# Self attention behind a head-wise qubit product: one folded weight matrix, and new orders on all engines

## The chip, the cores and the metric

The kernel runs on one core of one Trainium2 chip. The metric is the device time of one execution in microseconds (us). TensorE's clock has two levels, 1.2 and 2.4 GHz; the granted clock in the profile is given as a share of the higher one.

## The reference

128 sequences of 32 tokens with 256 values each pass through a cross attention over 257 context rows, a self attention with a "qubit" term and a feed-forward part, and a mixture of 16 experts and a shared one, each with a residual. The change concerns the self attention, with 8 heads of 32 values and 8 qubit values for each head. Cut to what matters:

```python
Q = einsum('bsh,nhd->bnsd', x, Wq) + bq      # K and V likewise
qq = einsum('bnsd,ndq->bnsq', Q, Wc2q) + bc2q
kq = einsum('bnsd,ndq->bnsq', K, Wc2q) + bc2q
dots = einsum('bnsq,bntq->bnst', qq, kq)
fid = dots / maximum(norm(qq)[..., :, None] * norm(kq)[..., None, :], EPS_COS)
qw = fid * (1.0 + 0.1 * sin(fid * pi))
cw = einsum('bnsd,bntd->bnst', Q, K) / sqrt(HD)
probs = softmax(RATIO * qw + (1.0 - RATIO) * cw)
heads = einsum('bnst,bntd->bnsd', probs, V)
x1 = layernorm(x + heads @ Wo + bo, g1, beta1)
qm = (x1 @ W1 + b1) @ Wm + bm
out = layernorm(x1 + (qe(qm) @ Wqo + bqo) @ W2 + b2, g2, beta2)
```

Here x is the normalised input of the layer, and everything is in float32.

## The kernel before

The program has five stages, each a block of its own with a barrier behind it: `phase_attend` (cross attention), `phase_blocks` (self attention up to `qm`), `phase_qubits`, `phase_route` and `phase_experts`. The change is in `phase_blocks`, in the list of weights that SP loads beforehand, and in the host's layouts.

`phase_blocks` works on 256 tokens (a pair of tiles of 128, 8 sequences) in each of 16 iterations (`N2`). It is a software pipeline written out by hand: in iteration i an engine issues, in a fixed order, pieces of pair i, i - 1, i - 2, i - 3 and i - 4, and 4 more iterations (`LAST`) drain it. Nothing but that order and the semaphores decides when a piece runs. Buffers in SBUF are double mostly; each of the eight PSUM banks is shared by two or three kinds of pieces, and the semaphores say when a bank is free.

The way of one pair: TensorE transposes the cross attention's result (`turn_an`, L731) and multiplies it by `w_concat` (`attend`, L740, in two halves j). VectorE adds the residual and takes statistics (`residual` L1046, `statistics`), GpSimd makes the reciprocal deviation (`deviation1`, L676 and L678), VectorE normalises (`normalise` L1064) to the tile `a`, TensorE transposes it (`turn_a`, L748) and ScalarE copies it to `a_t`. From `a_t` come `queries` (L763), `keys` (L753) and `values` (L772), four matmuls of 256 columns each. ScalarE adds the biases and writes queries and keys to `qk`. `to_qubits` (L781) multiplies `qk` by `w_c2q`, whose 64 columns are 8 heads with 8 qubit values: two matmuls, with queries and keys side by side in 512 columns, the result in 64 partitions. ScalarE writes it out as `cq` and squared as `squares`. `norms` (L793) sums the squares by head: four matmuls with 8 columns. Roots, reciprocals and `spread_norms` (L811) lead to the factor of `fid`; `dots` (L805), in two halves of four heads, gives the products of the qubit values. `plain` (L824) gives the products of queries and keys, as 64 matmuls of 32x32 in four groups r of 16, each on its own 32 rows of the array. `finish`, `maxima`, `lessen`, `exp`, `totals`, `probabilities` and `turn_probs` are the softmax, `weigh` (L839, four groups b of 16 matmuls of 32x32) and `output` (L851) the attention's result, and `turn_v1` (L859) with `qubits` (L869) ends with `qm`. GpSimd also adds `beta2` to x1 (`residual_shifted`, tile `x1_b`, L696) and `bo` to a (`keep`, tile `a_bo`, L684).

Constant products of weights are made in the stage itself, once: `fold_in` (two of 8 products, L711) and `fold_shift` (8 products, L717) for `W1 @ Wm`, and `fold_back` (L723) for `Wqo @ W2`. A group of `plain`, `weigh` or `dots` that follows another of its kind waits until that one is done (`plain_sum`, `att_sum`, `dots_sum`).

## Time and profile before

| | us |
|---|---|
| median of 3 runs | 2084.21 (2081.43 to 2087.96) |
| the profiled execution | 2093.53 |
| its span, first to last instruction | 2091.7 |
| the self attention's stage in it, first matmul to last piece of VectorE | 430.6 to 810.6 |
| mean granted clock of TensorE over the span | 0.945 |

Times within the execution are counted from the start of the span. Busy times of an engine are sums of its instructions; TensorE's matmuls are pipelined and their ends are modelled, so what a piece costs is read from its start and the start of the next. A matmul in float32 shows as two records, so "x8" in a row of TensorE's timeline are four matmuls.

### The profile page before, as it was taken

How to read it: one execution, taken by the hardware profiler on the slowest of the kernel's cores; microseconds unless marked ns; L12 is line 12 of the kernel's file. 1: busy time of each engine (PE TensorE's matmuls, PEld its weight loads, DVE VectorE, ACT ScalarE, POOL GpSimd, SP SyncE). 2: the span in 40 equal slices, each digit the busy share in tenths (PEclk: the TensorE clock that was granted, in tenths of full speed). 3: DMA queues.
4: the chain of work that ended last, by engine and by line, in shares of the span. 5: the costliest groups of instructions: out<-in, count | busy, mean ns of one | idle time of the engine just before them, and what ended most of it. 6: DMA issues, size and time to landing. Idle time of an engine off the chain costs nothing.

```text
span 2091.7 us, 40789 instructions
## 1 busy us (share of the span) xinstructions
PE 1970.5 (94%) x15712; PEld 1513.8 (72%) x15712; DVE 1285.9 (61%) x3127; ACT 784.9 (38%) x1382; POOL 333.9 (16%) x617
## 2 busy tenths in 40 slices
PE   5889989889999996879999999999999999999998
PEld 3444444356777774558888888888888888888887
DVE  4777877736777765975555555555555555555554
ACT  2666666634555542432222222222222222222222
POOL 4545555211222211430000000000000000000000
PEclk9999999987999975559999999999999999999999
DMA  5554555110011001100000000000000000000002
GB/s 170 150 150 136 157 166 155 29 39 22 22 33 32 23 12 61 36 31 16 16 1 16 16 16 1 16 16 16 3 14 16 16 16 1 16 16 1 1 11 71
DMA packets 67951, 90.74 MB, mean 43 GB/s; under 512 B 10288, under 2 KB 44208, under 8 KB 67504
## 3 DMA queue, kind: packets, MB, share of 16 engines
q1 hardware_dynamic: 46256, 50.25, 8.2%
q10 hardware_dynamic: 21504, 37.88, 5.7%
q8 instruction: 127, 2.08, 0.4%
q14 instruction: 64, 0.52, 0.1%
HBM read 73.00 MB, written 14.73 MB: 42 GB/s over the span
## 4 chain that ended last, share of the span: by engine, by line
PE 55%; issue 0%; DVE 0%; DVEq 0%
PE y_ps L1635 19%; PE gate_ps L1620 18%; PE up_ps L1620 18%; DVE q_all L1702 0%; DVEq L1593 0%
## 5 line engine op out<-in xcount | busy, mean ns | idle before, releaser
L1660 ACT ACTIVATE silu<-gate_ps 128x512 f32<-128x512 f32 x272 | 162.4, 597 | 845.2 <-PE gate_ps L1620 845.2
L1686 DVE TENSOR_TENSOR h<-up_ps,silu 128x512 f32<-128x512 f32 x272 | 188.0, 691 | 453.5 <-PE up_ps L1620 453.5
L1635 PE MATMUL y_ps<-w_hi,h_hi 128*128 128x256 f32 x1088 | 307.6, 283 | 1.6 <-issue 1.6
L1635 PE MATMUL y_ps<-w_lo,h_hi 128*128 128x256 f32 x1088 | 307.4, 283 | 0.0
L1635 PE MATMUL y_ps<-w_hi,h_lo 128*128 128x256 f32 x1088 | 307.4, 282 | 0.0
L1702 DVE SCALAR_TENSOR_TENSOR q_all<-y_ps,comb_all,q_all 128x256 f32<-128x256 f32 x544 | 237.8, 478 | 73.1 <-PE y_ps L1635 72.2
L490 DVE TENSOR_REDUCE top<-s_ps 128x1 f32<-128x257 f32 x512 | 196.7, 414 | 80.9 <-PE s_ps L240 80.2
L1635 PEld LDWEIGHTS y_ps<-w_hi,h_hi 128*128 128x128 f32 x1088 | 207.7, 191 | 7.7 <-issue 1.8
L1635 PEld LDWEIGHTS y_ps<-w_lo,h_hi 128*128 128x128 f32 x1088 | 207.4, 191 | 6.7
L1635 PEld LDWEIGHTS y_ps<-w_hi,h_lo 128*128 128x128 f32 x1088 | 208.1, 191 | 0.0
L359 ACT ACTIVATE probs<-t_ps 128x512 f32<-128x512 f32 x256 | 153.7, 604 | 86.9 <-PE t_ps L249 80.8
L1693 DVE TENSOR_TENSOR h_lo<-h,h_hi 128x512 fp32r<-128x512 f32 x272 | 185.1, 681 | 0.0
L1620 PE MATMUL gate_ps<-c_hi,w_hi 128*128 128x512 f32 x544 | 170.7, 395 | 3.2 <-PEq L54 3.2
L1620 PE MATMUL gate_ps<-c_hi,w_lo 128*128 128x512 f32 x544 | 172.0, 398 | 0.0
L1620 PE MATMUL up_ps<-c_lo,w_hi 128*128 128x512 f32 x544 | 171.9, 398 | 0.0
L1620 PE MATMUL gate_ps<-c_lo,w_hi 128*128 128x512 f32 x544 | 171.6, 397 | 0.0
L1620 PE MATMUL up_ps<-c_hi,w_lo 128*128 128x512 f32 x544 | 171.4, 396 | 0.0
L1620 PE MATMUL up_ps<-c_hi,w_hi 128*128 128x512 f32 x544 | 169.6, 393 | 0.0
L1654 ACT CAST h_hi<-h 128x512 fp32r<-128x512 f32 x272 | 166.2, 611 | 1.0 <-DVE h L1686 1.0
L240 PEld LDWEIGHTS s_ps<-k_stack,q_stack 128*128 128x128 bf16 x512 | 42.0, 99 | 118.6 <-DVE top L490 86.8
L240 PE MATMUL s_ps<-k_stack,q_stack 128*128 128x257 bf16 x512 | 112.9, 282 | 15.2 <-DVE top L490 10.2
L1620 PEld LDWEIGHTS gate_ps<-c_lo,w_hi 128*128 128x128 f32 x544 | 103.1, 189 | 24.6
(216 smaller groups left out, 3129.4 us busy)
## 6 DMA issues: line engine op xcount, KB each, us to landing
ctx_sb<-in_ctx_t ACTq DMA_DIRECT2D x32, 1028.0 KB, 7.0
raw<-in_experts SPq DMA_DIRECT2D x17, 768.0 KB, 4.2
parts_scratch<-kv_parts SPq DMA_DIRECT2D x96, 64.5 KB
k_stack<-parts_scratch SPq DMA_DIRECT2D x64, 96.8 KB
x_sb<-in_x ACTq DMA_DIRECT2D x32, 128.0 KB, 2.9
x_c<-in_x SPq DMA_DIRECT2D x16, 256.0 KB, 2.9
x_scratch<-x_b SPq DMA_DIRECT2D x16, 256.0 KB, 2.2
x_f<-x_scratch SPq DMA_DIRECT2D x16, 256.0 KB, 2.7
```

The lines of the kernel that those rows point to most:

```text
L240: nc.tensor.matmul(s_ps[:, n % SB, 0:KEYS], q_stack[:, g % QR, b, 4 * blk:4 * blk + 4, :].rearrange("p h t -> p (h t)"), k_stack[:, g % KR ...
L359: nc.scalar.activation(probs[:, g % 2, b, c, :], t_ps[:, n % 2, :], ACT.Exp).then_inc(s["exp_out"], 1)
L490: nc.vector.tensor_reduce(top[:, b, blk:blk + 1], s_ps[:, n % SB, 0:KEYS], AX, ALU.max).then_inc(s["top_out"], 1)
L1620: mm = nc.tensor.matmul(ps[u % 2][:], wp[:, e % 2, which, k, inner], t[cp][:, k, span], start=(i == 0), stop=(i == len(terms) - 1))
L1635: mm = nc.tensor.matmul(y_ps[j % 2][:, c, :], hp[:, 2 * (j % 2) + half, P * c:P * (c + 1)], wp[:, e % 2, 2, half, :], start=(i == 0), stop ...
L1654: nc.scalar.copy(h_hi[:, u % 4], h[:, u % 2]).then_inc(s["hi_out"], 1)
L1660: nc.scalar.activation(silu[:, u % 2], gate_ps[u % 2][:], ACT.Silu).then_inc(s["silu_out"], 1)
L1686: nc.vector.tensor_tensor(h[:, u % 2], up_ps[u % 2][:], silu[:, u % 2], ALU.mult).then_inc(s["h_out"], 1)
L1693: nc.vector.tensor_tensor(h_lo[:, u % 4], h[:, u % 2], h_hi[:, u % 4].bitcast(F32), ALU.subtract).then_inc(s["lo_out"], 1)
L1702: nc.vector.scalar_tensor_tensor(t["y_all"][:, g, :], y_ps[j % 2][:, c, :], t["comb_all"][:, g, e:e + 1], t["y_all"][:, g, :], ALU.mult, A ...
```

## The change

- The host now gives `wq_t` and `wk_t` (the transposed query and key weights) and `w_c2q` twice side by side. The new `fold_bits` multiplies them in iteration 0 to `w_bits`, 256 rows with 128 columns (64 for the queries' qubit values, 64 for the keys'), and the bias to `b_bits`; VectorE's `bits_out` copies them out of PSUM.
- `to_qubits` multiplies `a_t` by `w_bits`: two matmuls of 256 columns, the result in 128 partitions. It no longer waits for `qk`. `cq` and `squares` have 128 partitions and 256 columns; `norms` is two matmuls with 16 columns (`mask16`).
- Every engine's order is new. Pairs of `plain`, `weigh` and `dots` groups, and the two halves of `attend`, stand together. `queries` come an iteration later than `keys`; `to_qubits`, `norms`, `spread_keys` and `finish` an iteration earlier. `fold_in` moves to iterations 1 and 2, `fold_shift` to 2. Some waits change with it.
- `wqo_t`, `w2` and `b2` are loaded by SP within `phase_blocks` instead of `phase_attend` (`late`).

TensorE, one iteration in the middle of the stage, before, from `turn_an` on (`x_k_ps` takes attend and keys, `vt_q_ps` queries, `c_dots_ps` the qubit values and dots, `n_ps` the norms):

```order
L731 MATMUL turn_ps<-ident,q_all 128x128 x4
L781 MATMUL c_dots_ps<-qk,w_c2q_c 64x512 x2
L839 MATMUL att_r_v_ps<-probs_t,v 32x32 x16
L740 MATMUL x_k_ps<-w_concat_c,an_t 128x256 x2
L839 MATMUL att_r_v_ps<-probs_t,v 32x32 x48
L740 MATMUL x_k_ps<-w_concat_c,an_t 128x256 x2
L824 MATMUL plain_ps<-qk 32x32 x16
L793 MATMUL n_ps<-mask,squares 128x8 x4
L851 MATMUL u_qm_ps<-wo_c,att_t 128x256 x4
```

And after:

```order
L739 MATMUL turn_ps<-ident,q_all 128x128 x4
L860 MATMUL att_r_v_ps<-probs_t,v 32x32 x32
L769 MATMUL vt_q_ps<-a_t,wq_self_c 128x256 x4
L748 MATMUL x_k_ps<-w_concat_c,an_t 128x256 x4
L830 MATMUL att_r_v_ps<-spread,same_c 128x512
L822 MATMUL c_dots_ps<-ck_blocks,cq 32x128 x16
L872 MATMUL u_qm_ps<-wo_c,att_t 128x256 x4
L845 MATMUL plain_ps<-qk 32x32 x32
L756 MATMUL turn_ps<-ident,a 128x128 x4
L880 MATMUL vt_q_ps<-ident,q_all 128x128 x4
L845 MATMUL plain_ps<-qk 32x32 x32
L802 MATMUL c_dots_ps<-a_t,w_bits 128x256 x2
```

The qubit product has gone to behind `turn_a` with half the columns, attend is whole, and small pieces stand in pairs.

VectorE, the same iteration, from the residual up to the normalised tile `a` that `turn_a` waits for, before and then after:

```order
L1046 TENSOR_TENSOR x<-x_k_ps,x_c 128x512
L1052 BN_STATS stats_c<-x 128x6 x2
L1054 MEMSET pause_cv 128x1
L1056 BN_AGGR mean_var_c<-stats_c 128x2 x2
L1077 TENSOR_SCALAR n<-n_ps 128x32
L1170 SCALAR_TENSOR_TENSOR q_all<-un,rstd_e,beta_c 128x256 x2
L1064 TENSOR_SCALAR a<-x,mean_var_c,rstd_c 128x256 x2
```

```order
L1072 TENSOR_TENSOR x<-x_k_ps,x_c 128x512
L1078 BN_STATS stats_c<-x 128x6 x2
L1080 MEMSET pause_cv 128x1
L1082 BN_AGGR mean_var_c<-stats_c 128x2 x2
L1119 TENSOR_TENSOR scaled<-att_r_v_ps,inv 128x512
L1125 SCALAR_TENSOR_TENSOR fid<-scaled,c_dots_ps 128x512
L1090 TENSOR_SCALAR a<-x,mean_var_c,rstd_c 128x256 x2
```

Between the statistics and `a` stand now the scaling and the fidelity of the pair before, instead of the norms and the end of the first layer norm of an older pair.

GpSimd, an iteration from `deviation1` on, before and then after:

```order
L676 TENSOR_TENSOR var_eps_c<-mean_var_c,eps 128x2
L678 TENSOR_TENSOR rstd_c<-var_eps_c,half 128x2
L688 TENSOR_TENSOR var_eps_e<-mean_var_e,eps 128x2
L690 TENSOR_TENSOR rstd_e<-var_eps_e,half 128x2
L696 TENSOR_TENSOR x_b<-x,beta_f 128x512
L684 TENSOR_TENSOR a_bo<-a,bo_c 128x512
```

```order
L682 TENSOR_TENSOR var_eps_c<-mean_var_c,eps 128x2
L684 TENSOR_TENSOR rstd_c<-var_eps_c,half 128x2
L702 TENSOR_TENSOR x_b<-x,beta_f 128x512
L694 TENSOR_TENSOR var_eps_e<-mean_var_e,eps 128x2
L696 TENSOR_TENSOR rstd_e<-var_eps_e,half 128x2
L690 TENSOR_TENSOR a_bo<-a,bo_c 128x512
```

The addition `x1_b` now follows the deviation that `a` waits for directly, and `a_bo` stands last.

The diff, cut to what is spoken of:

```diff
+        late = {n: sb(n + "_c", list(w[n].shape)) for n in ("wqo_t", "w2", "b2")}
...
+                for n, dst in late.items():
+                    sp.dma_start(dst[:], w[n]).then_inc(late_in, 16)
...
                 for i in range(N2 + LAST):
+                    if in_range(i):
+                        deviation1(i)
                     if in_range(i - 1):
                         residual_shifted(i - 1)
-                        keep(i - 1)
-                    if in_range(i):
-                        deviation1(i)
                     if in_range(i - 3):
                         deviation2(i - 3)
+                    if in_range(i):
+                        keep(i)
...
-                def to_qubits(i, m):
-                    if m == 0:
-                        pe.wait_ge(s["qk_out"], 4 * (i + 1))
-                        if i:
-                            pe.wait_ge(s["fid_out"], i)
-                    mm = nc.tensor.matmul(c_dots_ps[0:64, :], loads["w_c2q"][:, m, :], qk[:, i % 2, m].rearrange("p z n -> p (z n)"),
-                                          start=(m == 0), stop=(m == KT - 1))
+                def fold_bits():
+                    for z, wt in ((0, "wq_t"), (1, "wk_t")):
+                        for k in range(KT):
+                            at = P * k + 64 * z
+                            for m in range(KT):
+                                nc.tensor.matmul(plain_ps[:, at:at + 64], loads[wt][:, m, P * k:P * (k + 1)], loads["w_c2q"][:, m, 0:64],
+                                                 start=(m == 0), stop=(m == KT - 1))
...
+                def to_qubits(i):
+                    pe.wait_ge(s["a_t_out"], i + 1)
+                    if i:
+                        pe.wait_ge(s["fid_out"], i)
+                    else:
+                        pe.wait_ge(s["bits_out"], 3)
+                    for k in range(KT):
+                        mm = nc.tensor.matmul(c_dots_ps[:, 0:2 * P], w_bits[:, k, :], a_t[:, i % 2, k, :], start=(k == 0), stop=(k == KT - 1))
+                    mm.then_inc(s["c_sum"], 1)
...
-                    for z in range(2):
-                        for j in range(2):
-                            at = SH * (2 * z + j)
-                            mm = nc.tensor.matmul(n2_ps[:, at:at + SH], squares[:, i % 2, z, P * j:P * (j + 1)], t["mask8"][0:64, :], start=True, stop=True)
+                    for j in range(2):
+                        mm = nc.tensor.matmul(n2_ps[:, HS * j:HS * (j + 1)], squares[:, i % 2, P * j:P * (j + 1)], t["mask16"][:], start=True, stop=True)
...
                 def spread_norms(i):
                     pe.wait_ge(s["spread_out"], i + 1)
+                    if i >= 2:
+                        pe.wait_ge(s["att_out"], 2 * (i - 1))
...
+                    if i == 0:
+                        fold_bits()
+                    if i == 1:
+                        fold_in(0)
+                    if i == 2:
+                        fold_in(1)
+                        fold_shift()
...
-                    nc.scalar.activation(cq[:, i % 2].rearrange("p z n -> p (z n)"), c_dots_ps[0:64, :], ACT.Identity,
-                                         bias=loads["b_c2q"][:, 0:1]).then_inc(s["cq_out"], 1)
+                    nc.scalar.activation(cq[:, i % 2], c_dots_ps[:, 0:2 * P], ACT.Identity, bias=b_bits[:, 0:1]).then_inc(s["cq_out"], 1)
```

## Rows read from the trace of the kernel before

**Rows 1.** Busy time by stretch (window: length, each engine's busy us (instructions), clock, DMA):

```profile
core 0: us, PE busy (x) PEld busy (x) DVE busy (x) ACT busy (x) POOL busy (x), PEclk, DMA share, GB/s
650.00:700.00 50.00, 49.41 (x801) 36.90 (x799) 39.31 (x85) 27.89 (x46) 13.91 (x16) 1.00 0.11 34
744.25:757.50 13.25, 13.16 (x154) 9.23 (x155) 6.47 (x17) 3.52 (x6) 1.12 (x2) 0.50 0.01 2
763.32:810.57 47.25, 39.10 (x647) 27.79 (x646) 25.23 (x61) 13.94 (x21) 4.64 (x7) 0.66 0.02 8
```

**Rows 2.** Timeline, TensorE, one iteration (start, length, engine, line, tiles, shapes, records):

```profile
606.91 0.65 PE L748 MATMUL turn_ps<-ident,a 128*128 128x128 f32 x4
607.50 1.00 PE L824 MATMUL plain_ps<-qk 32*32 32x32 f32 x64
608.43 1.12 PE L811 MATMUL att_r_v_ps<-spread,same_c 128*128 128x512 f32 x2
609.40 1.89 PE L763 MATMUL vt_q_ps<-a_t,wq_self_c 128*128 128x256 f32 x8
611.12 1.89 PE L753 MATMUL x_k_ps<-a_t,wk_self_c 128*128 128x256 f32 x8
612.85 0.95 PE L869 MATMUL u_qm_ps<-w_m,v_t 128*128 128x8 f32 x8
613.66 1.97 PE L772 MATMUL att_r_v_ps<-wv_self_c,a_t 128*128 128x256 f32 x8
615.47 0.60 PE L731 MATMUL turn_ps<-ident,q_all 128*128 128x128 f32 x4
616.00 1.93 PE L781 MATMUL c_dots_ps<-qk,w_c2q_c 128*64 128x512 f32 x4
617.86 0.45 PE L839 MATMUL att_r_v_ps<-probs_t,v 32*32 32x32 f32 x32
618.25 1.13 PE L740 MATMUL x_k_ps<-w_concat_c,an_t 128*128 128x256 f32 x4
619.30 1.56 PE L839 MATMUL att_r_v_ps<-probs_t,v 32*32 32x32 f32 x96
620.79 1.13 PE L740 MATMUL x_k_ps<-w_concat_c,an_t 128*128 128x256 f32 x4
621.85 0.45 PE L824 MATMUL plain_ps<-qk 32*32 32x32 f32 x32
622.24 1.06 PE L793 MATMUL n_ps<-mask,squares 64*128 64x8 f32 x8
623.22 1.99 PE L851 MATMUL u_qm_ps<-wo_c,att_t 128*128 128x256 f32 x8
625.14 0.31 PE L805 MATMUL c_dots_ps<-ck_blocks,cq 32*32 32x128 f32 x4
...
626.00 0.66 PE L859 MATMUL vt_q_ps<-ident,q_all 128*128 128x128 f32 x4
626.59 0.64 PE L805 MATMUL c_dots_ps<-ck_blocks,cq 32*32 32x128 f32 x16
627.16 0.55 PE L748 MATMUL turn_ps<-ident,a 128*128 128x128 f32 x3
```

**Rows 3.** Timeline, all engines: normalisation in iteration 1 and in a later one:

```profile
454.62 1.26 POOL L696 TENSOR_TENSOR x_b<-x,beta_f 128x512 f32<-128x512 f32 x1
454.69 1.67 DVE L1064 TENSOR_SCALAR a<-x,mean_var_c,rstd_c 128x256 f32<-128x256 f32 x2 [1.02 <-POOL rstd_c L678]
...
601.71 0.69 DVE L1046 TENSOR_TENSOR x<-x_k_ps,x_c 128x512 f32<-128x512 f32 x1 [2.04 <-PE x_k_ps L740]
...
604.93 0.73 DVE L1064 TENSOR_SCALAR a<-x,mean_var_c,rstd_c 128x256 f32<-128x256 f32 x2 [0.59 <-POOL rstd_c L678]
```

**Rows 4.** Timeline, TensorE, iteration 2 of the stage, the first transposes of a:

```profile
476.33 0.90 PE L748 MATMUL turn_ps<-ident,a 128*128 128x128 f32 x3 [1.91 <-DVE a L1064]
```

**Rows 5.** Timeline, TensorE, to_qubits of two successive pairs at the stage's end:

```profile
737.48 1.50 PE L781 MATMUL c_dots_ps<-qk,w_c2q_c 128*64 128x512 f32 x3
...
763.32 1.07 PE L781 MATMUL c_dots_ps<-qk,w_c2q_c 128*64 128x512 f32 x2
```

More of the change, by code:

```diff
@@ L891, in _ @@
                     if in_range(i - 1):
-                        plain(i - 1, 0)
-                        norms(i - 1)
+                        queries(i - 1, 0)
+                        queries(i - 1, 1)
+                    if in_range(i):
+                        attend(i, 0)
+                        attend(i, 1)
+                    if in_range(i - 1):
+                        spread_norms(i - 1)
+                        dots(i - 1, 0)
+                        dots(i - 1, 1)
                     if in_range(i - 3):
@@ L896, in _ @@
                     if in_range(i - 1):
[L897 removed]
+                        plain(i - 1, 0)
                         plain(i - 1, 1)
+                    if i == 0:
[5 more added lines that the diff above has]
+                        fold_shift()
+                    if in_range(i):
+                        turn_a(i)
                     if in_range(i - 4):
@@ L901, in _ @@
                     if in_range(i - 1):
-                        dots(i - 1, 1)
-                    if i == 0:
-                        fold_in(0)
-                        fold_in(1)
-                    if i == 1:
-                        fold_shift()
-                    if in_range(i):
-                        turn_a(i)
-                    if in_range(i - 1):
                         plain(i - 1, 2)
                         plain(i - 1, 3)
-                        spread_norms(i - 1)
                     if in_range(i):
-                        queries(i, 0)
-                        queries(i, 1)
-                        keys(i, 0)
-                        keys(i, 1)
+                        to_qubits(i)
+                        values(i)
+                        norms(i)
                     if in_range(i - 4):
@@ L921, in _ @@
                     if in_range(i):
-                        values(i)
+                        keys(i, 0)
+                        keys(i, 1)
+                    if in_range(i - 2):
+                        weigh(i - 2, 0)
+                        weigh(i - 2, 1)
             @block.scalar
@@ L1030, in _, with bits_out @@
             def _(dve):
+                def bits_out():
+                    dve.wait_ge(s["bits_sum"], 1)
+                    nc.vector.tensor_copy(w_bits[:].rearrange("p k n -> p (k n)"), plain_ps[:, 0:2 * P]).then_inc(s["bits_out"], 1)
+                    for z in range(2):
+                        half = slice(64 * z, 64 * z + 64)
+                        nc.vector.tensor_tensor(b_bits[half, :], plain_ps[half, 2 * P + z:2 * P + z + 1], loads["b_c2q"][half, :], ALU.add).then_inc(s["bits_out"], 1)
                 def fold_out():
@@ L1733, in build @@
         }
-        t["blocks_in"] = {n: sb(n + "_c", list(w[n].shape)) for n in ("w_concat", "wq_self", "wk_self", "wv_self", "w_c2q", "b_qk", "b_c2q", "b_v",
-                                                                      "bo", "mask_c", "same", "ident_s", "wo", "g1", "beta1",
-                                                                      "w1_t", "wm", "b1", "bm", "wqo_t", "w2", "b2")}
         t["w_m"] = sb("w_m", [P, KT, NQ])
@@ L1745, in build @@
         t["route_in"] = {n: sb(n + "_f", list(w[n].shape)) for n in ("g2", "beta2", "gate", "gate_bias")}
-        phase_blocks(nc, t, w, x, x1_dram)
+        with ExitStack() as until_routing:
+            t["blocks_in"] = {n: until_routing.enter_context(nc.sbuf_tensor(n + "_c", list(w[n].shape), F32))
+                              for n in ("w_concat", "wq_self", "wk_self", "wv_self", "w_c2q", "wq_t", "wk_t", "b_qk", "b_c2q", "b_v", "bo", "mask_c",
+                                        "same", "ident_s", "wo", "g1", "beta1", "w1_t", "wm", "b1", "bm")}
+            phase_attend(nc, t, w, x, ctx_t, parts_dram)
+            if STOP == 2:
+                return dumps(nc, ctx, t)
+            phase_blocks(nc, t, w, x, x1_dram)
         phase_qubits(nc, t)
```

128 lines of the change are left out of this document (65 added, 63 removed).

## The prediction

> **What bounds the kernel now.** The change lies in the stage of the self attention. I read the busy time of each engine by stretch first: the reader is to see that in the steady part of this stage TensorE is busy 49.41 of 50 us at the full clock level (2.4 GHz), VectorE 39.31, ScalarE 27.89, GpSimd 13.91 [rows 1]. A share of busy time does not say who waits for whom, so I read one iteration of TensorE's timeline next [rows 2]. It repeats after 627.16 - 606.91 = 20.25 us, and each piece begins within 0.1 us of the modelled end of the one before: no piece waits long. So TensorE's own list of pieces sets the period, and a change of this stage is worth what it takes from that list, until another engine's chain gets longer than the list. The stages ahead of and behind this one are not touched, apart from a few loads of weights.
>
> **The price of each piece** is taken from start to start, since the ends are modelled [rows 2]: turn_a 0.59; plain for two row groups 0.93; spread_norms 0.97; queries 1.72; keys 1.73; qubits 0.81; values 1.81; turn_an 0.53; to_qubits 1.86; weigh, one group, 0.39; half of attend 1.05; weigh, three groups, 1.49; the other half of attend 1.06; plain, one group, 0.39; norms 0.98; output 1.92; dots and plain interleaved 0.86; turn_v1 0.59; the second half of dots 0.57. Their sum is 20.25.
>
> **The change, part by part, in one iteration.**
> The folded product: to_qubits was 2 matmuls of 512 columns, 1.86 us. Now it is 2 of 256 columns, half of a queries piece (1.72 / 2 = 0.86) and about 0.1 for the waiting weight load in front of the next piece, as values (1.81) has over keys (1.73): 0.95. Gain 0.91.
> The norms: 4 matmuls with few columns took 0.98, all of it weight loads; now there are 2, with twice the partitions but the same 128 columns of weights: 0.49. Gain 0.49.
> Attend in one piece: two halves cost 1.05 + 1.06, four matmuls in a row 1.72 as in queries, and 0.1 in front of the waiting spread_norms. Gain 0.29.
> Weigh by two: 0.39 + 1.49 before. A group followed by another waits for it and costs 0.55, the last 0.39, so two pairs cost 2 x 0.94 = 1.88. No change.
> Dots and plain by two: before 0.39 + 0.86 + 0.57 + 0.93 = 2.75. After, two pairs of plain (2 x 0.93), and the halves of dots behind one another; the second waits until the first is done, so about 0.70 + 0.57 = 1.26. Together 3.12. Loss 0.37, because the overlap of dots with a plain group of other rows goes.
> Edges: a large piece ahead of small ones costs about 0.2 more (output 1.92 against 1.72). Keys and spread_norms get such a neighbour, to_qubits loses it. Loss 0.30.
> Sum: -0.91 - 0.49 - 0.29 + 0.37 + 0.30 = -1.02 us in an iteration, a period of 19.2 us. Its ends: all the gains and none of the losses give -1.69; the removed matmuls less twice the losses give -0.35. I take the middle, because each of its terms has a row of its own kind.
> The row that prices a small piece is 0.55 us for 16 matmuls of 32x32 when another follows. The Trainium skill ("TensorE: Matmul & The Clock Gate", Part 3: Packing small matmuls) gives a pack of tiles its first matmul's duration and some 4 ns for each further tile, about 0.25 us for 16 as an estimate from that page; by it the loss on dots and plain would be near nothing and the sum about -1.4. The trace doesn't agree, and the trace is used.
>
> **What the other engines do in the new order.** ScalarE writes half as many columns in two evacuations and keeps its three table loads; it was the least busy of the three. VectorE keeps its operations; one iteration's work (about 0.79 of the period) still fits into 19.2 us, with less to spare. The tightest place is the normalised tile a, for which turn_a waits. Before, it is done 3.95 us after the residual begins (601.71 to 604.93 + 0.73) [rows 3]. Two things are added. First, the scale and fidelity operations (2 x 0.69, by the residual's duration, which has the same shape) now stand ahead of it, in place of about 1.0 us of other work: +0.35. Second, GpSimd now begins its 1.26 us addition x1_b just when rstd is done. In iteration 1 of the kernel before that happened too, and the normalisation took 1.67 instead of 0.73 us [rows 3]: +0.94. So a is done at most 5.2 us after the residual. On TensorE the new list has spread_norms 1.06, dots 1.26, output 1.92 and plain 0.93 between attend and turn_a, 5.2 us. That is a tie: I take no stall, and price 0 to 0.9 us an iteration for the range. The work behind turn_a (a copy on ScalarE ahead of to_qubits) is covered by turn_v1 and plain, 1.5 us. GpSimd's addition a_bo moves to the end of its iteration, where nobody waits for it.
>
> **Start and end of the stage.** The new fold_bits (12 small products) stands in iteration 0 where fold_in stood, behind attend and ahead of the wait for a; it is hidden by that wait as fold_in was. The 24 other fold products, at 0.98 / 4 = 0.245 each, now come as 8 in iteration 1 (2.0 us, in place of 8 before) and 16 in iteration 2 (3.9 us), where TensorE had waited 1.91 us for a [rows 4]: +2.0. In the drain, to_qubits (1.9), norms (1.5 at half clock) and two weigh groups (0.9) of pairs 15 and 13 have been done earlier, queries (1.9) comes in, and the last weigh pieces are begun an iteration earlier (1.4): about -4 of the 47 us that the drain takes [rows 1]. The weights wqo_t, w2 and b2 are fetched by SP in this stage behind the four small loads, and needed only in iteration 17, 300 us later: nothing, or up to 1 us if they delay the load that GpSimd waits for first.
> Total: iterations 4 to 15 are 12 x -1.02 = -12.2; iterations 1 to 3 -3.1; folds +2; drain -4: **-17 us**. The profiled execution took 2093.5 us (span 2091.7), the median of the runs is 2084.2, 0.4% less. I expect a profiled span of about 2075 and a median of 2084.2 - 17 = **2067 us**.
>
> **Rivals.**
> More is gained: the losses on small pieces stay out (-1.4 to -1.7 in each of 15 iterations, -23) and the drain gives 2 more: about 2057 us. For it: every removed matmul is on the engine that bounds. Against it: small pieces have never been cheap in [rows 2].
> The tile a becomes the bound: the tie above is lost by 0.5 us in each of 15 iterations, so 7.5 of the 17 go: 2075 us. TensorE's rows would then show a wait for VectorE ahead of turn_a, and a period of 19.7.
> The clock, which ends slower. In iteration 15 of the kernel before, TensorE was at its lower level (1.2 GHz) from 744.25 to 757.5, though it had been and was busy 99% of the time [rows 1]; from one to_qubits to the next it took 763.32 - 737.48 = 25.84 us instead of 20.25 [rows 5], 5.6 us more for 13.25 us at the lower level, 0.42 us for each. The new order has plain, turn_a, turn_v1 and plain in one stretch of 3.1 us, with no large matmul, and weigh, turn_an, weigh in another of 2.4; and it takes a microsecond of large matmuls away. If the lower level came in each iteration, the gain would be gone from 17 / 0.42 = 40 us more at that level, 3 us in each of 13 iterations; slower by 0.3% (6.3 us) from 55 us. At 6 us in each it gives 2084 - 17 + 33 = 2100 us. Against it: before, the longest such stretch (dots to plain, from 625.14 to spread_norms) was 3.3 us or more and the steady part mostly kept the full level, so the new stretches are no longer than the old.
> The Trainium skill (same page, Part 1: HAM oscillation) ties the lower level to gaps in which TensorE idles; by it alone this rival could not come from pieces that stand back to back. The fall at 744.25 came without such a gap, so the rival keeps a chance.
>
> **How the numbers follow.** About 0.3% (6.3 us) is what a measurement can tell from no change. The forecast holds with 0.56 (its own range 2060 to 2073), more gained 0.14, tile a 0.20, the clock 0.10, of which half ends beyond 2090. Faster by over 0.3% takes the first two, most of the third (2075 is under 2078): 0.75; within 0.3% the rest of the third and half of the clock's: 0.17; slower 0.08. The range reaches from the low rival to the costly end of the tie (0.9 x 15 = 13.5, 2081): 2054 to 2081.
>
> **What would show it.** TensorE's period in the middle of the stage 19.2 us; a norms piece of 0.49 and a to_qubits piece of 0.95; no wait of TensorE for VectorE over 0.3 us there; the normalisation at 1.3 to 1.7 us in every iteration, beside x1_b; the stage of the experts as long as before. Wrong would be: a period of 20 or more with waits ahead of turn_a, or a granted clock under 1.0 in most stretches between iterations 4 and 15; or a period under 18.8, which would mean that small pieces side by side cost less than their rows say.

## Result and profile after

The kernel after takes **2052.28 us** (median of 4 executions, 2050.01 to 2058.05), beside 2082.82 us for the kernel before (4 executions, 2080.14 to 2087.96). The ratio is 0.9855, with a 95% interval of 0.9826 to 0.9884: faster by 1.5%, some 30 us. Forecast were 17, and 2052.3 lies 1.7 us below the low end of the range. In two later comparisons the ratio was 0.984.

TensorE's timeline first, one iteration of the profiled execution of after (start, length, engine, line, tiles, shapes, records), to be laid beside [rows 2]:

```profile
600.39 0.66 PE L739 MATMUL turn_ps<-ident,q_all 128*128 128x128 f32 x4
600.98 1.00 PE L860 MATMUL att_r_v_ps<-probs_t,v 32*32 32x32 f32 x64
601.91 1.99 PE L769 MATMUL vt_q_ps<-a_t,wq_self_c 128*128 128x256 f32 x8
603.75 1.89 PE L748 MATMUL x_k_ps<-w_concat_c,an_t 128*128 128x256 f32 x8
605.47 1.02 PE L830 MATMUL att_r_v_ps<-spread,same_c 128*128 128x512 f32 x2
606.42 1.37 PE L822 MATMUL c_dots_ps<-ck_blocks,cq 32*32 32x128 f32 x32
607.72 1.99 PE L872 MATMUL u_qm_ps<-wo_c,att_t 128*128 128x256 f32 x8
609.64 1.00 PE L845 MATMUL plain_ps<-qk 32*32 32x32 f32 x64
610.58 0.66 PE L756 MATMUL turn_ps<-ident,a 128*128 128x128 f32 x4
611.07 0.60 PE L880 MATMUL vt_q_ps<-ident,q_all 128*128 128x128 f32 x4
611.60 1.00 PE L845 MATMUL plain_ps<-qk 32*32 32x32 f32 x64
612.54 1.13 PE L802 MATMUL c_dots_ps<-a_t,w_bits 128*128 128x256 f32 x4
613.50 1.89 PE L778 MATMUL att_r_v_ps<-wv_self_c,a_t 128*128 128x256 f32 x8
615.23 0.51 PE L810 MATMUL n_ps<-mask,squares 128*128 128x16 f32 x4
615.60 1.04 PE L890 MATMUL u_qm_ps<-w_m,v_t 128*128 128x8 f32 x8
616.49 1.97 PE L761 MATMUL x_k_ps<-a_t,wk_self_c 128*128 128x256 f32 x8
618.39 1.00 PE L860 MATMUL att_r_v_ps<-probs_t,v 32*32 32x32 f32 x64
619.33 0.66 PE L739 MATMUL turn_ps<-ident,q_all 128*128 128x128 f32 x4
```

The period is 619.33 - 600.39 = 18.94 us (18.93 in most iterations) instead of 20.25, and each piece still begins before the modelled end of the last, by 0.06 to 0.17 us. The list of pieces is still the bound. Piece by piece, from start to start, before and after:

| piece | before | after | measured | forecast |
|---|---|---|---|---|
| to_qubits | 1.86 | 0.96 | -0.90 | -0.91 |
| norms | 0.98 | 0.37 | -0.61 | -0.49 |
| attend | 1.05 + 1.06 | 1.72 | -0.39 | -0.29 |
| plain and dots | 2.75 | 0.94 + 0.94 + 1.30 | +0.43 | +0.37 |
| weigh | 1.88 | 0.93 + 0.94 | -0.01 | 0 |
| all others (edges) | 10.67 | 10.84 | +0.17 | +0.30 |
| sum | 20.25 | 18.94 | -1.31 | -1.02 |

The windows of the stage, again of after; the columns are those of [rows 1]:

```profile
core 0: us, PE busy (x) PEld busy (x) DVE busy (x) ACT busy (x) POOL busy (x), PEclk, DMA share, GB/s
650.00:700.00 50.00, 48.75 (x938) 39.26 (x928) 39.41 (x88) 30.82 (x53) 13.22 (x15) 1.00 0.09 27
743.25:750.25 7.00, 6.74 (x143) 4.50 (x144) 5.26 (x15) 4.16 (x6) 0.90 (x2) 0.51 0.01 2
714.15:772.00 57.85, 50.65 (x946) 38.14 (x936) 37.72 (x92) 22.31 (x38) 10.13 (x13) 0.84 0.04 11
```

The first line answers to the first of [rows 1]: TensorE is nearly as full as before (48.75 us beside 49.41), at the full clock level. From the last turn_an to the end of the last `qm` it is 57.85 us (third line) with a granted clock of 0.84; the same stretch of the profiled before (736.95 to 810.4) was 73.4 us at 0.69. This is the first sign of a second cause, the clock.

The normalisation of tile `a` on VectorE, and GpSimd's addition beside it:

```profile
607.79 0.70 POOL L684 TENSOR_TENSOR rstd_c<-var_eps_c,half 128x2 f32<-128x2 f32 x1
608.46 1.26 POOL L702 TENSOR_TENSOR x_b<-x,beta_f 128x512 f32<-128x512 f32 x1
608.65 1.54 DVE L1090 TENSOR_SCALAR a<-x,mean_var_c,rstd_c 128x256 f32<-128x256 f32 x2
```

The forecast collision is there in each iteration from the second on: 1.54 instead of the 0.73 us of [rows 3]. `a` is done at 610.19, `turn_a` begins at 610.58 behind plain, and nobody waits: the tie is won by a few tenths.

**Where an execution spends its time.** The table gives, for the profiled execution of each kernel, the stretch from the first `turn_an` to the fifth (4 periods), from there to the last `turn_an` (11 periods), on to the end of the last `qm` (drain), and the rest. In brackets stands how many us of it TensorE was granted the lower level, read from windows of 0.25 us; for the drain without the last fall, which begins 1 to 17 us ahead of the stage's end in nearly all kernels and reaches into the next stages. (In `drain_spread` and `combined`, below, it begins only behind the stage's end.)

| kernel | first turn_an at | 4 periods | 11 periods | drain | rest |
|---|---|---|---|---|---|
| before | 430.6 | 81.9 (37.5) | 224.4 (3.4) | 73.4 (41.0) | 1281.3 |
| before, again | 422.8 | 86.6 (47.8) | 232.0 (20.5) | 62.4 (13.7) | 1281.2 |
| after | 425.3 | 80.4 (37.5) | 208.4 (0) | 57.9 (13.7) | 1279.5 |
| after, again | 428.6 | 78.0 (30.7) | 208.4 (0) | 57.6 (10.2) | 1279.8 |
| after, third | 421.9 | 76.2 (27.3) | 208.5 (0) | 58.0 (13.7) | 1281.7 |

The first stage, which is not touched, ends up to 12 us earlier or later from one execution to another. So a profiled span alone tells little of a few us, and the stretches tell more.

With the whole drain counted, the stage had 87.0 and 87.1 us at the lower level in the two profiles of before, and 56.0, 45.6 and 45.8 in the three of after. Ahead of the stage and behind it the sums overlap: 147 and 133 us before, 138, 145 and 134 after. So the difference in clock lies in the changed stage.

### The profile page after: what moved, and what is told of

It reads as the page before. It is cut to its first block, busy times and chain, and to the rows that moved or that the text cites. A ratio compares the mean times of both kernels' runs of the same rounds, so it can differ in the third digit from the quotient of the medians.

```text
span 2051.5 us, 40761 instructions
## 1 busy us (share of the span) xinstructions
PE 1932.0 (94%) x15672; PEld 1503.8 (73%) x15672; DVE 1279.3 (62%) x3130; ACT 775.6 (38%) x1382; POOL 336.1 (16%) x617
## 4 chain that ended last, share of the span: by engine, by line
PE 56%; issue 0%; DVE 0%; DVEq 0%
PE y_ps L1672 19%; PE gate_ps L1657 19%; PE up_ps L1657 19%; DVE q_all L1739 0%; DVEq L1630 0%
## 6 DMA issues: line engine op xcount, KB each, us to landing
parts_scratch<-kv_parts SPq DMA_DIRECT2D x96, 64.5 KB
```

## The experiments

In the runs' texts "drain" and "period" are used as above. A ratio is to the kernel before, in the same comparison.

### Both kernels again

> The kernel before, unchanged, profiled anew. Theory A (the order of the drain): the time from turn_an of the last pair to the last piece of the self attention is again 68 us or more (73.6 in the first profile, 58.0 in the changed kernel), whatever the clock does. Theory B (chance of the clock): the lower clock level falls elsewhere this time, and the same stretch takes 62 us or less. Ratio to the kernel before 0.997 to 1.003 in both.

> The changed kernel, unchanged, profiled anew. Both theories: 28 to 32 us faster than before. A: 57 to 59 us from turn_an of the last pair to the end of the self attention, as in the first profile. B: that stretch differs by 4 us or more from the first profile, with the clock.

Measured: 2088.30 us (2083.18 to 2099.26), ratio 1.000 [0.9971, 1.0029], and 2053.41 us (2051.95 to 2054.29), ratio 0.9843 [0.9822, 0.9865]. The period was 20.24 and 18.93. Theory A fails: the drain of before was 62.4 us this time, 11 less than at first, with 27 us less at the lower level. That is theory B but for half a us; yet the drain of after stayed at 57.6, where B wanted it to move. The before again shows what its executions can lose in steady iterations:

```profile
590.00:597.25 7.25, 7.05 (x181) 4.28 (x179) 5.11 (x8) 3.80 (x7) 1.79 (x2) 1.00 0.24 76
597.25:611.25 14.00, 13.90 (x158) 9.95 (x158) 7.17 (x19) 3.87 (x6) 1.10 (x2) 0.51 0.01 2
611.25:618.00 6.75, 6.75 (x36) 5.42 (x35) 5.09 (x13) 4.55 (x8) 3.80 (x4) 1.00 0.17 51
```

TensorE was busy for 7.05 of 7.25 us at the full level, then for 13.90 of 14 us at the lower one, and that iteration took 26.27 instead of 20.24 us.

**The clock in numbers.** All 60 executions of before whose clock is on record (49 beside the runs of the four later comparisons, the 10 of `before_again`, the first profiled one; 2074.2 to 2101.5 us, median 2087.2) lie along a line over their mean granted clock (0.940 to 0.955, mean 0.948): 1.75 us less for each 0.001 more, with a correlation of -0.92. 0.001 of a span of 2085 us is 4.2 us at the lower level, so the line says 0.42 us for each us there, just what the forecast had read from iteration 15 [rows 5]. The 14 executions of after (median 2052.3) have a mean clock of 0.955. At 0.955, which only one execution of before reached (2075.05 us), the line gives 2075.6 for before, with an error of about 1.5 us. So of 34.9 us between the medians, **about 23.4 are there at equal clock, and about 11.5 come with the clock**. The lower level in the stage says the same: 31 to 42 us less of it, at 0.42, are 13 to 17 us.

### The folded product alone, and the new orders alone

`fold_old_orders` has the folded product (to_qubits and norms halved, `fold_bits`, wider `cq` and `squares`), and each engine's order as before.

```diff
                 for i in range(N2 + LAST):
                     if in_range(i):
                         turn_an(i)
                     if in_range(i - 1):
-                        to_qubits(i - 1, 0)
-                        to_qubits(i - 1, 1)
+                        to_qubits(i - 1)
...
+                        fold_bits()
```

> The folded product, two matmuls for the norms and the late loads, but in the orders of the kernel before on all engines (fold_bits beside fold_in in iteration 0). If TensorE's list of pieces sets the period: 20.25 - 0.91 - 0.49 = 18.85 us a pair, so about 21 us faster than before in 15 iterations, and less than the new orders add in the drain. If a chain of other engines holds the old order at 20.2: within 5 us of before, and the whole gain belongs to the orders.

> The folded product in the old orders, a second time, as the measure beside the two that follow: about 2060 us, a period of 18.71 us without a fall of the granted clock, and several falls of 3.4 us in steady iterations, each at the start of output and worth 1.7 us.

`new_doubled` is the kernel after, with the work that the folding saves put back: to_qubits and norms are issued twice.

```diff
-                    for k in range(KT):
+                    for k in (0, 1, 0, 1):
...
-                    for j in range(2):
+                    for j in (0, 1, 0, 1):
```

> The changed kernel with the matmuls of to_qubits and of norms issued twice (the same results, the old price of the two pieces). If TensorE's list sets the period: 19.09 + 0.86 + 0.37 = 20.3 us a pair, 16 to 20 us slower than the changed kernel. If the list has slack: under 8 us slower.

`product_doubled` has the first of these two edits alone.

> The kernel after with the folded product issued twice in each iteration (the second writes the same values). Theory 1 (the list of TensorE is the period, and one product costs its 0.86 to 0.96 us): period 19.8 to 19.9, 15 x 0.9 = 13 to 14 us more, about 2066 us. If the new orders alone keep the clock up: no falls in steady iterations and a scatter of its runs under 6 us; if the long period brings the falls: falls of 3.4 us in steady iterations and a scatter over 8 us. Rival: the shorter product was not what the period gained by: under 5 us more.

| | median (range) | ratio | period | 4 periods | 11 periods | drain |
|---|---|---|---|---|---|---|
| fold_old_orders | 2060.52 (2058.44 to 2062.65) | 0.9879 [0.9860, 0.9899] | 18.71 | 76.8 (30.7) | 214.9 (17.1) | 59.7 (13.7) |
| fold_old_again | 2058.05 (2053.06 to 2071.0) | 0.9855 [0.9809, 0.9901] | 18.71 | 77.0 (30.7) | 209.6 (6.8) | 61.5 (17.1) |
| new_doubled | 2073.75 (2066.86 to 2078.73) | 0.9943 [0.9914, 0.9971] | 20.24 | 80.1 (23.9) | 222.7 (0) | 58.2 (10.2) |
| product_doubled | 2067.81 (2059.17 to 2071.58) | 0.9907 [0.9874, 0.9940] | 19.79 | 81.1 (30.7) | 219.8 (3.4) | 58.7 (13.7) |

Three things follow. First, the folded product carries the whole gain of the list, and more: in the old orders the period is 18.71, which is **shorter** than the 18.93 of after. The new order costs TensorE 0.22 us an iteration. Second, the product's price is right: issued twice it costs 19.79 - 18.93 = 0.86 us, and the kernel gets 16 us slower than the third run of after beside it (13 by the list). Third, `new_doubled` has before's period, to 0.01 us, and is still 0.57% faster than before (14 us by the medians of the comparison). Its mean clock is 0.956, and the line puts before at 2074.2 there: nearly all of its gain, 13 us, comes with the clock, and 0.5 us is there at equal clock. Its stage had 38.6 us at the lower level, where before had 87. So the new orders alone keep the clock up, without a shorter list. (`product_doubled` has the same mean clock as after, 0.955, though one fall of 3.4 us in its 11 periods and a scatter of 12 us.) The folded product in the old orders falls, in its first profile five times in the 11 periods and in its second twice. One of these, at the lower level for 3.4 us:

```profile
core 0: us, PE busy (x) PEld busy (x) DVE busy (x) ACT busy (x) POOL busy (x), PEclk, DMA share, GB/s
545.25:548.75 3.50, 3.50 (x11) 2.64 (x10) 2.83 (x12) 2.67 (x4) 1.26 (x2) 0.53 0.02 5
```

```profile
544.94 0.62 PE L811 MATMUL n_ps<-mask,squares 128*128 128x16 f32 x4
545.40 3.66 PE L873 MATMUL u_qm_ps<-wo_c,att_t 128*128 128x256 f32 x8
```

The piece `output` began right behind norms, and took 3.6 us instead of 1.9: 1.7 us lost, and the period of that iteration was 20.40 instead of 18.71. The Trainium skill ("TensorE: Matmul & The Clock Gate", Part 1, HAM oscillation) ties falls to waits of TensorE between its matmuls. This trace differs: in the 3.4 us ahead of this fall TensorE was busy for 3.25 us, ahead of that at 597.25 for 3.23, and it waited only twice for 0.1 us, between groups of weigh. Such short waits stand in every iteration, and there are more of them in after, which did not fall: 5.3 us in its 11 periods, beside 3.2 in those of before.

With all 8 executions of this kernel (median 2059.3, mean clock 0.951) the line over the clock splits the way from before to after: product alone 28 us, of them 23 at equal clock and 5 by the clock; new orders 7 us, of them about 1 at equal clock and 6 by the clock. Taken the other way round, by `new_doubled` (the folded product twice, in place of the old one), the orders come first and give 13 us by the clock, and the folded product then adds nothing to it. So the list's gain belongs to the product, but the clock's gain can't be shared out between the two: it depends on which of them comes first.

### Does the place of a small piece set the falls?

```diff
 before_plain_later
                     if in_range(i - 1):
-                        plain(i - 1, 0)
                         norms(i - 1)
                     if in_range(i - 3):
                         output(i - 3)
                     if in_range(i - 1):
+                        plain(i - 1, 0)
                         dots(i - 1, 0)
```

> The kernel before with one move: the first plain group stands behind output instead of ahead of norms. The same pieces, the same list of 20.25 us. Theory (the lower clock level comes after a stretch of small pieces, and the old order's stretches are at the edge): the stretch behind output grows from 3.5 to 3.9 us and that ahead of output shrinks; falls of the clock in the steady iterations move from 7 us behind turn_an to 13 us behind it and get more frequent, 3 or more a run, 5 us or more slower than before. Rival (the falls come by the phase of the run alone): 0 to 2 falls in the steady iterations as before, ratio 0.997 to 1.003.

`fold_plain_later` is the same edit on the folded product in the old orders; `fold_attend_whole` brings the halves of attend together behind the weigh groups.

```diff
 fold_attend_whole
                         weigh(i - 3, 0)
-                    if in_range(i):
-                        attend(i, 0)
-                    if in_range(i - 3):
                         weigh(i - 3, 1)
                         weigh(i - 3, 2)
                         weigh(i - 3, 3)
                     if in_range(i):
+                        attend(i, 0)
                         attend(i, 1)
```

> The folded product in the old orders, with the first plain group moved from ahead of norms and output to behind them, ahead of dots. List: as in the kernel before with this edit, 0.1 us less than 18.71. Theory 1 (the small pieces right ahead of output are the place of the fall): the falls at output go, the steady part is 3 to 8 us shorter than that of the folded product in the old orders, and the runs scatter less. Theory 2 (the place is fixed by how the whole iteration loads TensorE, wherever the pieces stand): as many falls as before, at output or elsewhere.

> The folded product in the old orders, and one edit of TensorE's list: the four weigh groups ahead of both halves of attend, which then are one piece. For the list: the forecast's term for attend in one piece is -0.29 us, so a period of 18.4 us; if weigh's first group costs the price of a small piece among others, 0.16 of it goes and the period is 18.6. For the clock: theory 1 (what lets it fall is the stretch of small pieces between large matmuls ahead of output, and the halves of attend cut it) gives more falls, with a longer stretch of weigh; theory 2 (the place is the long way back from attend to output, 0.9 us of plain and norms, and attend is merely before it) gives falls at the same place and number, about 5 of 12 iterations; theory 3 (the fewer columns of large matmuls side by side matter, as in the new orders) gives none.

| | median (range) | ratio | period | 11 periods | drain |
|---|---|---|---|---|---|
| before_plain_later | 2083.93 (2080.09 to 2087.92) | 0.9983 [0.9959, 1.0006] | 20.13 | 224.8 (6.8) | 64.5 |
| fold_plain_later | 2051.85 (2044.48 to 2063.18) | 0.9825 [0.9784, 0.9866] | 18.39 | 204.5 (3.4) | 60.1 (13.7) |
| fold_attend_whole | 2052.59 (2050.87 to 2066.03) | 0.9844 [0.9798, 0.9889] | 18.68 | 206.0 (0) | 60.1 (13.7) |

On the kernel before the edit does what its rival said: two falls in the 11 periods, ratio 0.9983. For the falls this does not decide the cause. Both edits of the folded product show fewer in their one profile (one and none, beside five and two), but the executions of both still scatter over 15 us and more, with clocks from 0.949 to 0.956. An edit of either side of the stretch did it about equally, which speaks against one guilty piece, and the profile of before_plain_later has four short falls, two in the 11 periods and two right ahead of them. What in the old orders lets the clock fall stays open.

For the list they are clear, and here the forecast's prices for small pieces show where they hold. Attend whole, in the old order:

```profile
636.51 2.11 PE L861 MATMUL att_r_v_ps<-probs_t,v 32*32 32x32 f32 x128
638.54 1.99 PE L747 MATMUL x_k_ps<-w_concat_c,an_t 128*128 128x256 f32 x8
640.47 0.45 PE L846 MATMUL plain_ps<-qk 32*32 32x32 f32 x32
```

Attend takes 1.93 us ahead of a small piece, where it takes 1.72 ahead of spread_norms in after, and the four weigh groups in a row 2.03, where cut by a half of attend they took 0.39 + 1.49. So 0.19 is won and 0.15 lost: -0.03 us an iteration (18.71 to 18.68), where -0.29 was the term for attend.

The first plain group behind output gives 0.32 us (18.71 to 18.39):

```profile
631.03 1.13 PE L747 MATMUL x_k_ps<-w_concat_c,an_t 128*128 128x256 f32 x4
632.00 0.51 PE L811 MATMUL n_ps<-mask,squares 128*128 128x16 f32 x4
632.36 1.97 PE L873 MATMUL u_qm_ps<-wo_c,att_t 128*128 128x256 f32 x8
634.26 0.45 PE L846 MATMUL plain_ps<-qk 32*32 32x32 f32 x32
...
635.38 0.66 PE L881 MATMUL vt_q_ps<-ident,q_all 128*128 128x128 f32 x4
```

It comes in three parts. Both plain groups and the half of dots take 1.12 us (634.26 to 635.38) instead of 0.38 + 0.86 in `fold_old_again`: 0.12. Norms directly behind attend takes 0.36 instead of 0.47 behind plain: 0.11. And the half of attend takes 0.97 ahead of norms instead of 1.06 ahead of plain: 0.09. With this edit, the old orders reach the total of after.

### The losing pairs, the drain and the start

`interleaved` is after with the pairs of dots and plain loosened again:

```diff
 interleaved
                         dots(i - 1, 0)
+                        plain(i - 1, 0)
                         dots(i - 1, 1)
...
-                        plain(i - 1, 0)
```

> The changed kernel with the small pieces mixed again: dots, plain, dots, output, plain instead of dots, dots, output, plain, plain. If pieces on other rows of the array overlap as in the old order, TensorE's list is 0.35 to 0.42 us shorter: a period of 18.5 to 18.6 us, and the time 5 to 6 us less, unless turn_a now waits for the tile a (then a period of 18.7). If the clock depends on the order of small pieces more than on the list: falls in the steady iterations, and 0 to 8 us slower.

`drain_spread` is after with `fold_back` (8 pairs of products) cut into 2, 2, 1 and 3, which stand in waits of iterations 17 to 19; `folds_early` is after with `fold_in` in iteration 0 and `fold_shift` in 1, as before.

```diff
 drain_spread
-                    if i == N2 + 1:
-                        fold_back()
...
+                    if i == N2 + 2:
+                        fold_back((2, 3))
...
+                    if i == N2 + 3:
+                        fold_back((5, 6, 7))
...
+                    if i == N2 + 1:
+                        fold_back((0, 1))
+                    if i == N2 + 2:
+                        fold_back((4,))
```

> The changed kernel with fold_back (8 products, 5.1 us at the lower level in iteration 17) spread over the waits of TensorE in iterations 17 to 19. If the drain is a chain through fold_back: its 57.8 us from the last turn_an fall by 2.5 to 4 us, and the time by as much. If the drain hangs on VectorE: under 1 us.

> The changed kernel with fold_in back in iteration 0 (behind fold_bits) and fold_shift in iteration 1. By the prediction the move of the folds costs 2 us; by the first four periods of the profiles (80.4 and 78.0 us against 76.8 in the old orders) 1 to 4 us: so 1 to 4 us faster than the changed kernel. If the wait for a in iteration 0 doesn't cover them, 0 to 2 us slower.

| | median (range) | ratio | period | 4 periods | 11 periods | drain | rest |
|---|---|---|---|---|---|---|---|
| interleaved | 2051.38 (2048.31 to 2052.45) | 0.9830 [0.9790, 0.9870] | 18.60 | 73.7 (23.9) | 204.7 (0) | 59.1 (17.1) | 1282.1 |
| drain_spread | 2052.78 (2051.98 to 2057.16) | 0.9838 [0.9791, 0.9885] | 18.93 | 80.4 (37.5) | 208.8 (0) | 50.4 (3.4) | 1281.9 |
| folds_early | 2054.71 (2048.64 to 2062.18) | 0.9850 [0.9804, 0.9896] | 18.93 | 74.7 (23.9) | 209.0 (0) | 57.1 (10.2) | 1279.6 |

The interleaving takes 0.33 us off the period, as expected. A plain group between the halves of dots costs next to nothing: the three together take 1.33 us (641.00 to 642.33), where the halves of dots alone took 1.30 in after.

```profile
641.00 0.64 PE L822 MATMUL c_dots_ps<-ck_blocks,cq 32*32 32x128 f32 x16
641.47 0.45 PE L845 MATMUL plain_ps<-qk 32*32 32x32 f32 x31
641.74 0.29 PE L822 MATMUL c_dots_ps<-ck_blocks,cq 32*32 32x128 f32 x1
641.74 0.19 PE L845 MATMUL plain_ps<-qk 32*32 32x32 f32 x1
641.75 0.65 PE L822 MATMUL c_dots_ps<-ck_blocks,cq 32*32 32x128 f32 x15
642.33 1.99 PE L872 MATMUL u_qm_ps<-wo_c,att_t 128*128 128x256 f32 x8
```

The shorter list also uncovers VectorE: the waits of TensorE's weight loads from 520 to 700 (what waited, for what, us in total, times, longest) now have a line that after's don't:

```profile
PEld turn_ps L756 <- DVE a L1090: 2.1, 9, 0.2
```

`drain_spread` shortens the drain by 7.5 us. Without the last fall 10.3 us less of it are at the lower level (4.3 us at 0.42 each), which leaves 3.2 for the edit; with the last fall, which here begins only behind the stage, it is 15 us less (6.3), which leaves 1.2. So the edit itself is worth 1 to 3 us, and the rest is clock. The four periods of folds_early are 1.5 us shorter than after's third, which had 3.4 us more at the lower level (1.4 us): moving the constant products from iterations 1 and 2 to 0 and 1 gives nothing at equal clock. What the third period wins (18.52 instead of 21.00 us) the first one loses (21.71 instead of 19.40), each at the same time on the lower level. In the totals each of the three edits is lost in the scatter.

### All at once

`combined` has these three edits together. `combined_pool` has GpSimd's order changed as well, so that its 1.26 us addition leaves the normalisation alone:

```diff
 combined_pool, GpSimd
                     if in_range(i):
                         deviation1(i)
-                    if in_range(i - 1):
-                        residual_shifted(i - 1)
                     if in_range(i - 3):
                         deviation2(i - 3)
                     if in_range(i):
+                        residual_shifted(i)
                         keep(i)
```

> The kernel after, a third time, as the measure beside the three that follow. Both theories: 2052 to 2054 us, ratio to before about 0.984, period 18.93 us, no fall of the granted clock in the steady iterations, last turn to the end of the queries and keys about 57.8 us.

> The kernel after with three edits at once: dots, plain group, dots, output, plain group in TensorE's list; fold_back spread over the waits of iterations 17 to 19; fold_in and fold_shift moved to iterations 0 and 1. Theory 1 (TensorE's list and its ends set the time, and gains add): period 18.60 us (15 x 0.33 = 5.0), drain 50 to 52 us (-6), first four periods about 74 us instead of 80 (-4): 8 to 15 us faster than after in the same call, 2039 to 2045 us. Theory 2 (what is gained at the ends is given back in the stages that follow or by the clock, as each edit alone suggests: -2.0, -0.6 and +1.3 us): 2050 to 2053 us, with the milestones of the profile as in theory 1.

> The combined kernel with GpSimd's steps in another order: deviation of tile b first, then the deviation of the tile three back, then the shifted residual, so that the normalising of tile a on VectorE runs beside no tensor_tensor of GpSimd's. Theory 1 (the two collide, and at the shorter period VectorE's tile a is late for TensorE by 0.2 us): the normalise takes 0.73 instead of 1.54 us, the wait ahead of turn_a goes, period 18.40, 3 us faster than combined. Theory 2 (TensorE's waits there have another cause, or the collision moves to another VectorE operation): period 18.60 or more, within 1 us of combined or slower.

| | median (range) | ratio | period | 4 periods | 11 periods | drain | rest |
|---|---|---|---|---|---|---|---|
| after_third | 2051.58 (2048.25 to 2058.27) | 0.9840 [0.9805, 0.9876] | 18.93 | 76.2 (27.3) | 208.5 (0) | 58.0 (13.7) | 1281.7 |
| combined | 2044.94 (2037.0 to 2049.2) | 0.9799 [0.9761, 0.9836] | 18.60 | 71.1 (17.1) | 204.8 (0) | 51.4 (6.8) | 1282.0 |
| combined_pool | 2044.00 (2040.0 to 2045.52) | 0.9798 [0.9764, 0.9833] | 18.41 | 75.6 (27.3) | 204.8 (3.4) | 51.8 (6.8) | 1282.1 |

From the first `turn_an` to the end, the profile of combined takes 1609.3 us, those of after 1626.2, 1623.8 and 1624.3: 15 us less, as theory 1 had it. But its stage had 23.9 us at the lower level, and those of after 45.6 to 56.0: at 0.42, some 10 of the 15 us are clock, and about 5 are left, which is what the list gives (15 x 0.33). The medians differ by 6.6 us, under the 8 to 15 of theory 1 (though 2044.9 is the end of its 2039 to 2045), and by the line 3 of them are clock. So the list's gain is there; that the drain and the first periods add theirs at equal clock isn't shown. With GpSimd's new order the normalisation has its old length, and the line of waits for `a` is gone:

```profile
602.26 0.69 DVE L1131 SCALAR_TENSOR_TENSOR fid<-scaled,c_dots_ps 128x512 f32<-128x512 f32 x1
602.86 0.73 DVE L1096 TENSOR_SCALAR a<-x,mean_var_c,rstd_c 128x256 f32<-128x256 f32 x2
```

```profile
608.67 1.27 POOL L702 TENSOR_TENSOR x_b<-x,beta_f 128x512 f32<-128x512 f32 x1
609.90 2.25 POOL L690 TENSOR_TENSOR a_bo<-a,bo_c 128x512 f32<-128x512 f32 x1
```

The period is 18.41, the 0.2 us that theory 1 gives. It is 3 us in 15 iterations, and the medians show 0.9: too little to tell. Both kernels are faster than before and after; which of the two is the better one isn't settled.

## Why the prediction was wrong

The direction, the bound and the list as the mechanism were right. What failed is the clock's term, put at nothing where about 11.5 us came with the clock, and in second place the size of the list's term, 4.5 us too small. Point by point:

- **The bound.** TensorE's list sets the period, before, after and in each experiment but the interleaved ones, where VectorE is late by 0.2 us. (The pieces of [rows 2] begin up to 0.19 us before the modelled end of the last, not within 0.1 us of it; prices from start to start are not touched by that.)
- **The term for the list was too small.** -1.32 us an iteration (20.25 to 18.93) instead of -1.02, 4.5 us over 15 iterations. The error is shared by three terms: edges (+0.17 for +0.30), norms (-0.61 for -0.49) and attend (-0.39 for -0.29). Keys and queries did get their 0.12 to 0.17 more, but values and two of the three kinds of transposes got shorter. Norms were taken as half of 0.98; they are 0.37 behind values, and were 0.47 behind plain in the old orders and 0.36 behind attend in `fold_plain_later`, so what stands ahead of a short piece sets part of its price. Attend gives 0.39 only because its neighbour changes too (0.19 in the old orders). The loss on dots and plain, +0.43 for +0.37, was right, against the packing rule weighed in the forecast; it is what `interleaved` wins back.
- **The sum's middle.** The range of the term had been -0.35 to -1.69, so the measured one is inside; what was too sure was the way from it to 2060 to 2073.
- **The folds, +2.** At 37.5 us of lower level in both, the four periods went from 81.9 to 80.4. Three shorter iterations make -4.0, so about +2.5 for the folded constants. The size was right, its reason was not: the forecast laid it on the move into iterations 1 and 2, and `folds_early`, which takes the move back, wins nothing. The same reckoning gives +2.4 for `fold_old_orders` (81.9 - 2.9 for 6.8 us less at the lower level - 3 x 1.54 = 74.4, measured 76.8), where no product was moved and only `fold_bits` came in. So the likely cause is that work, which the forecast had as hidden; no run takes it out.
- **The drain, -4.** At 13.7 us of lower level in both: 62.4 to 57.9, -4.5. The size was right, in one profile of each; the folded product in the old orders has 2.7 of it already (59.7, also at 13.7). The profiled execution of before, on which the forecast rested, had 41.0 us there.
- **The tile `a`.** The collision and its size (0.94 forecast, 0.81 measured) were right, the tie went the kernel's way, and the rival came true only when the period was made shorter.
- **The clock, the step that failed.** The forecast put its term at nothing; about 11.5 us were measured. It stood in the forecast as a risk with one sign, though its price was right to the second digit (0.42). The term was set to zero because "before, [...] the steady part mostly kept the full level". That was read from one profile. The times were there to be asked: a kernel that loses 0.42 us for each us at the lower level, with 82 us of it in the stage (37.5 + 3.4 + 41.0), and whose four known executions lie between 2081.4 and 2093.5 us, has something to give back. A mean clock of 0.955 instead of 0.948 made about 11.5 us of the 35 between the kernels' medians. The new orders alone reach that clock (0.956 in `new_doubled`), the folded product alone comes to 0.951; why either keeps TensorE at the full level longer is not shown. With the list's 4.5 us this accounts for the miss (17 + 4.5 + 11.5 = 33, where 31 to 35 were measured).

The reading at equal clock, -23.4 us, is near what the forecast's own kind of sum comes to with the measured terms: -19.8 for the list, +2.5, and -4.5 for the drain make -21.8.

## What to carry to other kernels

Where TensorE is the bound, list its pieces from start to start and price a piece by its neighbours too: a group of 16 small matmuls of plain cost 0.03 us between the halves of dots and 0.38 to 0.55 elsewhere, and pairing groups of the same kind lost 0.3 us an iteration here. Set each execution's time against its granted clock before a forecast is made: the slope gives the price of the lower level, and the distance from the best clock what a better order may give back, though not which order does it. And compare stretches between fixed points of the program at equal clock: here the medians of four to six executions hid edits of 3 to 5 us, and of 15 us that a stage had become shorter, 10 were clock.

## What the runs showed of the hardware

- TensorE's granted clock fell to the lower level while the engine was 97% to 99% busy at the full one, at 597.25 in the second profile of before and at 545.25 in that of the folded product in the old orders, with no wait over 0.1 us in the 3.4 us ahead; a short fall took 3.4 us at the lower level and cost 1.7 us, and a long one (14 us) 6.0 us.
- GpSimd's `tensor_tensor` held up VectorE's normalisation: two instructions of 0.73 us together took 1.54 beside it and 0.73 without (the first of them up to 1.22 instead of 0.41), and GpSimd's own `a_bo` took 1.26 us in the first iterations and later 1.72 in before, 2.13 in after, 1.80 in interleaved and 2.25 in combined_pool; which of VectorE's instructions lengthened it was not tested. The Trainium skill ("SBUF — State Buffer", Who interferes with whom) describes one pair of ports that these two engines lock by turns; the trace agrees, as the VectorE instruction that began 0.19 us behind the addition (608.46 + 1.26 = 609.72) ended only after it (608.65 + 1.22 = 609.87).
- 64 matmuls of 32x32 in four groups cost 2.03 us in a row on TensorE, and 1.88 (that piece not counted) with half of attend, 128x256, behind the first group.
- The end of the untouched first stage moved between 421.9 and 433.9 us from one profile to another, and the stages behind took 1279.5 to 1282.1.
